# Transformer block on one core: the down projection of expert pairs 4 to 11 as three products of split operands

**Profile.** How to read it: one execution, slowest core, us unless ns; L and a number is a source line. 1 busy time by engine, 2 the same in 40 slices (tenths; PEclk the granted TensorE clock), 3 DMA queues, 4 the chain that set the end, 5 groups by cost and what they waited for, 6 DMA issues and landing times.

```text
span 271.8 us, 6009 instructions
## 1 busy us (share of the span) xinstructions
PE 233.3 (86%) x2264; PEld 160.8 (59%) x2278; DVE 181.9 (67%) x478; ACT 133.7 (49%) x217; POOL 125.7 (46%) x141
## 2 busy tenths in 40 slices
PE   5789099599869999999799999997898779999980
PEld 2456088366547757555477666654675646788860
DVE  3689817879885756996986659978846473453323
ACT  2556415633881568419844594188511842242211
POOL 4334501101833495353364873443537534867522
PEclk9999759959997999999999999999999999999997
DMA  7986142113671322343358414432556004718201
GB/s 159 221 172 115 27 95 73 23 27 103 204 251 39 100 97 50 86 128 94 77 176 267 123 36 98 128 95 61 158 194 195 0 10 126 207 56 251 99 0 40
DMA packets 40127, 30.30 MB, mean 111 GB/s; under 512 B 17786, under 2 KB 31138, under 8 KB 40098
## 3 DMA queue, kind: packets, MB, share of 16 engines
q1 hardware_dynamic: 39522, 29.58, 40.3%
q0 software_dynamic: 144, 0.26, 0.6%
q10 hardware_dynamic: 432, 0.07, 0.2%
HBM read 22.98 MB, written 1.31 MB: 89 GB/s over the span
## 4 chain that ended last, share of the span: by engine, by line
PE 39%; DVE 20%; SPq 12%; ACT 12%; issue 8%; POOL 5%; DMA 2%; POOLq 0%; ACTq 0%; DVEq 0%
PE y_ps L1235 6%; SPq L323 5%; PE gate_ps L1193 3%; DVE pair_sb L908 3%; PE gate_ps L1195 3%; PE gate_ps L1194 3%; DVE row_max L824 3%; PE score_ps L1212 3%; ACT pair_sb L659 2%; ACT L659 2%; SPq L375 2%; PE y_ps L1212 2%; PE work_a L1149 2%; SPq L295 2%; ACT x L558 2%
## 5 line engine op out<-in xcount | busy, mean ns | idle before, releaser
L474 POOL TENSOR_TENSOR pair_sb<-pair_sb,route_wide 128x512 f32<-128x512 f32 x64 | 81.8, 1285 | 76.5 <-DMA route_wide<-route_dram 28.3
L659 ACT ACTIVATE pair_sb<-gate_ps 128x512 f32<-128x512 f32 x64 | 38.2, 597 | 73.8 <-PE gate_ps L1195 72.8
L1235 PE MATMUL y_ps<-pair_sb,down_t 128*128 128x512 f32 x96 | 50.7, 610 | 0.0
L1193 PE MATMUL gate_ps<-x_hi,gu_hi 128*128 128x512 f32 x64 | 41.6, 650 | 6.6 <-ACT pair_sb L659 6.6
L908 DVE TENSOR_TENSOR pair_sb<-pair_sb,up_even 128x512 f32<-128x512 f32 x32 | 21.9, 685 | 32.4 <-ACT pair_sb L659 24.3
L908 DVE TENSOR_TENSOR pair_sb<-pair_sb,up_odd 128x512 f32<-128x512 f32 x32 | 21.8, 681 | 17.6 <-PE up_odd L1195 8.2
L1195 PE MATMUL gate_ps<-x_lo,gu_hi 128*128 128x512 f32 x64 | 25.4, 397 | 0.0
L1194 PE MATMUL gate_ps<-x_hi,gu_lo 128*128 128x512 f32 x64 | 25.4, 397 | 0.0
L1193 PEld LDWEIGHTS gate_ps<-x_hi,gu_hi 128*128 128x128 f32 x64 | 12.3, 192 | 21.9 <-ACT pair_sb L659 11.8
L835 DVE STREAM_TRANSPOSE probs_t<-probs 128x1024 f32<-128x1024 f32 x16 | 19.1, 1226 | 0.4 <-ACT probs L625 0.4
L824 DVE TENSOR_REDUCE row_max<-score_ps 128x8 f32<-128x512 f32 x28 | 17.9, 680 | 0.7 <-PE score_ps L1092 0.7
(11 more groups left out here) (218 smaller groups left out, 464.7 us busy)
## 6 DMA issues: line engine op xcount, KB each, us to landing
route_wide<-route_dram SPq DMA_DIRECT2D x128, 128.0 KB, 3.1
qk_parts<-qk_split SPq DMA_DIRECT2D x36, 68.0 KB, 2.0
carry_kept<-carry_kept SPq DMA_DIRECT2D x4, 514.0 KB, 4.0
heads_out<-in_L_attn_x SPq DMA_DIRECT2D x5, 256.0 KB, 4.1
pair_sb<-in_L_ffn_gate_up_proj SPq DMA_DIRECT2D x4, 256.0 KB, 6.5
route_wide<-in_L_ffn_gate_up_proj SPq DMA_DIRECT2D x4, 256.0 KB, 4.8
v_own<-v_rows SPq DMA_DIRECT2D x48, 18.0 KB, 1.9
x_sb<-in_L_attn_x SPq DMA_DIRECT2D x3, 256.0 KB, 3.9
```

The lines of the kernel that those rows point to most:

```text
L474: pool.tensor_tensor(hidden[:, p % HB, :], gated[:, n % GB, :], route_wide[:, n % RING, :], ALU.mult).then_inc(hidden_ready, 1)
L659: act.activation(silu_sb[:, p % 2, :], gate_ps[:], ACT.Silu).then_inc(silu_ready, 1)
L1193: pe.matmul(ps, w_hi, a_hi, start=start, stop=False)
L1235: pe.matmul(y_ps[:], down_t[:, p, :], hidden[:, p % HB, :], start=(p == 0), stop=(p == PAIRS - 1)).then_inc(down_done, 1)
```

**Starting point.**

- median of three runs: 276.95 us (273.88 to 278.51)
- profiled execution: its time, its span: 273.59 us, 271.8 us
- mean granted TensorE clock: 0.957 of full speed
- busy: TensorE, VectorE, ScalarE, GpSimd: 233.3, 181.9, 133.7, 125.7 us
- silu on ScalarE, 128x512 from PSUM: 64 times, 597 ns each
- multiplication by up on VectorE, 128x512: 64 times, 685 and 681 ns each
- routing multiplication on GpSimd, 128x512: 64 times, 1285 ns each
- TensorE idle ahead of the first gate product, waiting for silu: 6.6 us in 5 times
- last sequence's down, 128x256: two halves of one pair start: 0.43 us apart

**Reference program.**

```python
def reference(x, Wq, bq, Wk, bk, Wv, bv, Wo, bo, cls_w, cls_bias, gate_up, down_proj):
    x = x + _layernorm(_L0_attn_ref(_layernorm(x), Wq, bq, Wk, bk, Wv, bv, Wo, bo))   # 16 heads, band of +-16
    x = x + _layernorm(_L0_ffn_ref(_layernorm(x), cls_w, cls_bias, gate_up, down_proj))
    return x

# inside _L0_ffn_ref: softmax scores, the six best experts of each token, weights times 2.5
    out0 = x * zero_w
    def body(out, xs):
        Wgu, Wd, we = xs
        gate, up = jnp.split(x @ Wgu.T, 2, axis=-1)
        y = jax.nn.silu(gate) * up @ Wd.T
        return (out + we[:, None] * y, None)
```

**Modification.** Down of pairs 4 to 11 becomes three products, high by high, low weight by high value and high weight by low value. For these pairs ScalarE copies the weighted values as their high part (`high_hidden`) and VectorE subtracts it for the low part (`low_hidden`), both three slots after the pair's gate and up, into two slots for each part. The weights of these pairs are split in the opening as those of gate and up are. GpSimd's product is written over `gated`, which has seven slots where it had six, beside four of `hidden`.

```diff
--- before.py
+++ after.py
@@ -60,8 +60,10 @@
     STAGES = [(hf, gp) for gp in range(HG // 2) for hf in range(2)]
     NSTAGE = len(STAGES)
     OPENING_STAGES = [(hf, gp) for hf in range(2) for gp in range(HG // 2)]
-    GB, HB = 6, 4
+    GB, HB = 7, 4
+    FIRST_SPLIT, SPLITS, PARTS_KEPT = PAIRS // 4, PAIRS // 2, 2
     LAG = 5
+    SPLIT_LAG = 3
     RING = 8
     AHEAD = 2
     AT_ONCE = 3
@@ -109,7 +111,9 @@
         cls_sb, cls_t = sb("cls_sb", [EXPERTS, P]), sb("cls_t", [P, EXPERTS])
         cls_bias_sb = sb("cls_bias_sb", [P, EXPERTS])
         gu_hi, gu_lo = (sb(n, [P, PAIRS, 2, P], F32R) for n in ("gu_hi", "gu_lo"))
-        down_t = sb("down_t", [P, PAIRS, P])
+        down_t = sb("down_t", [P, PAIRS - SPLITS, P])
+        down_hi, down_lo = (sb(n, [P, SPLITS, P], F32R) for n in ("down_hi", "down_lo"))
+        hidden_hi, hidden_lo = (sb(n, [P, PARTS_KEPT, S], F32R) for n in ("hidden_hi", "hidden_lo"))
 
 
         x_sb = sb("x_sb", [P, TILES, P])
@@ -162,8 +166,8 @@
         route_t = sb("route_t", [ROUTED, S])
         route_wide = sb("route_wide", [P, RING, S])
         route_dram = nc.dram_tensor("route_dram", [ROUTED, S], F32).ap()
-        pair_sb = sb("pair_sb", [P, 2 + GB + HB, S])
-        silu_sb, gated, hidden = pair_sb[:, 0:2], pair_sb[:, 2:2 + GB], pair_sb[:, 2 + GB:]
+        pair_sb = sb("pair_sb", [P, 2 + GB, S])
+        silu_sb, gated = pair_sb[:, 0:2], pair_sb[:, 2:]
         y_t = k_f
         tail_sb = sb("tail_sb", [P, 2, TILES, P])
         ffn, ffn_n = tail_sb[:, 0], tail_sb[:, 1]
@@ -207,6 +211,7 @@
             "logits_done", "r_shift_ready", "r_exp_ready", "zero_w_ready", "route_ready", "route_turned",
             "route_t_ready"))
         route_out = sem("route_out")
+        hidden_hi_ready, hidden_lo_ready = map(sem, ("hidden_hi_ready", "hidden_lo_ready"))
         route_in = [sem(f"route_in_{r}") for r in range(RING)]
         gate_done, up_done, silu_ready, gated_ready, hidden_ready, down_done = map(sem, (
             "gate_done", "up_done", "silu_ready", "gated_ready", "hidden_ready", "down_done"))
@@ -220,12 +225,32 @@
                 return False, k - half
             return True, (k if k < half else k - DOWN_TURNS)
 
-        def turn_target(k, gu, down):
+        def split(p):
+            return FIRST_SPLIT <= p < FIRST_SPLIT + SPLITS
+
+        def splits_upto(e, p):
+            return e * SPLITS + min(max(p - FIRST_SPLIT, 0), SPLITS)
+
+        def whole_down(p):
+            return down_t[:, p if p < FIRST_SPLIT else p - SPLITS]
+
+        def has_low(k):
+            is_gu, n = turn_piece(k)
+            return is_gu or split(4 * n)
+
+        def lows(k):
+            return sum(has_low(i) for i in range(max(k, 0)))
+
+        def turn_target(k, high):
 
             is_gu, n = turn_piece(k)
             if is_gu:
-                return gu[:, 2 * n:2 * n + 2].rearrange("p a s m -> p (a s m)")
-            return down[:, 4 * n:4 * n + 4].rearrange("p a m -> p (a m)")
+                return (gu_hi if high else gu_lo)[:, 2 * n:2 * n + 2].rearrange("p a s m -> p (a s m)")
+            if split(4 * n):
+                at = 4 * n - FIRST_SPLIT
+                return (down_hi if high else down_lo)[:, at:at + 4].rearrange("p a m -> p (a m)")
+            at = 4 * n if n == 0 else 4 * n - SPLITS
+            return down_t[:, at:at + 4].rearrange("p a m -> p (a m)")
 
         def at_least(eng, signal, count):
 
@@ -244,7 +269,7 @@
         SLOTS = [*LATE, *EARLY]
         TURNED_PE = {(-6, 1): range(4, 12)}
         TURNED_ACT = {(-6, 1): range(4, 8), (-6, 2): range(8, 12)}
-        TURNED_DVE = {(-8, 2): range(0, 4), (-5, 0): range(8, 12)}
+        TURNED_DVE = {(-8, 2): range(0, 4), (-6, 2): range(4, 8), (-5, 0): range(8, 12)}
 
 
         SP_AT = dict(x_again=-7, parts=-3, values=(0, 1, 2, 3), values_second=(-6, -5, -4, -3), x=4, keep=7, store=7)
@@ -470,8 +495,7 @@
                 n = e * PAIRS + p
                 pool.wait_ge(route_in[n % RING], 32 * (n // RING + 1))
                 pool.wait_ge(gated_ready, n + 1)
-                at_least(pool, down_done, n + 1 - HB)
-                pool.tensor_tensor(hidden[:, p % HB, :], gated[:, n % GB, :], route_wide[:, n % RING, :],
+                pool.tensor_tensor(gated[:, n % GB, :], gated[:, n % GB, :], route_wide[:, n % RING, :],
                                    ALU.mult).then_inc(hidden_ready, 1)
 
             def tail_deviations(e):
@@ -551,7 +575,7 @@
 
                 if 0 <= n < TURNS:
                     act.wait_ge(turned, n + 1)
-                    act.activation(turn_target(n, gu_hi, down_t), turn_ps[n % 4][:], ACT.Copy).then_inc(turned_hi, 1)
+                    act.activation(turn_target(n, True), turn_ps[n % 4][:], ACT.Copy).then_inc(turned_hi, 1)
 
             def normalise(dst, src, r, sh, signal):
                 for j in range(TILES):
@@ -657,6 +681,15 @@
                 act.wait_ge(gate_done, n + 1)
                 at_least(act, gated_ready, n - 1)
                 act.activation(silu_sb[:, p % 2, :], gate_ps[:], ACT.Silu).then_inc(silu_ready, 1)
+
+            def high_hidden(e, p):
+                n, k = e * PAIRS + p, splits_upto(e, p)
+                act.wait_ge(hidden_ready, n + 1)
+                if p - PARTS_KEPT >= FIRST_SPLIT:
+                    act.wait_ge(down_done, n + 1 - PARTS_KEPT)
+                else:
+                    at_least(act, down_done, n + 1 - PARTS_KEPT - (PAIRS - SPLITS))
+                act.activation(hidden_hi[:, k % PARTS_KEPT], gated[:, n % GB, :], ACT.Copy).then_inc(hidden_hi_ready, 1)
 
             def take_y(e, a):
                 if e == LAST:
@@ -715,6 +748,9 @@
                                 silu(e, p)
                             if b is not None and slot == (-1 if late is not None else -3):
                                 high_x2(b)
+                        e, p = pair_of(slot - SPLIT_LAG, late, early)
+                        if phase == 2 and e is not None and split(p):
+                            high_hidden(e, p)
                         if front is not None and at == ACT_AT["first_norm"]:
                             first_norm(a)
                         if b is not None:
@@ -768,10 +804,10 @@
 
             def turned_low(n):
 
-                if turn_piece(n)[0]:
+                if has_low(n):
                     dve.wait_ge(turned_hi, n + 1)
-                    dve.tensor_tensor(turn_target(n, gu_lo, None), turn_ps[n % 4][:],
-                                      turn_target(n, gu_hi, None).bitcast(F32), ALU.subtract).then_inc(turned_lo, 1)
+                    dve.tensor_tensor(turn_target(n, False), turn_ps[n % 4][:],
+                                      turn_target(n, True).bitcast(F32), ALU.subtract).then_inc(turned_lo, 1)
 
             def statistics(st, m, tile):
                 for j in range(TILES):
@@ -904,9 +940,15 @@
                 n = e * PAIRS + p
                 dve.wait_ge(silu_ready, n + 1)
                 dve.wait_ge(up_done, n + 1)
-                at_least(dve, hidden_ready, n + 1 - GB)
+                at_least(dve, down_done, n + 1 - GB)
                 dve.tensor_tensor(gated[:, n % GB, :], silu_sb[:, p % 2, :], up_ps[p % 2][:],
                                   ALU.mult).then_inc(gated_ready, 1)
+
+            def low_hidden(e, p):
+                n, k = e * PAIRS + p, splits_upto(e, p)
+                dve.wait_ge(hidden_hi_ready, k + 1)
+                dve.tensor_tensor(hidden_lo[:, k % PARTS_KEPT], gated[:, n % GB, :],
+                                  hidden_hi[:, k % PARTS_KEPT].bitcast(F32), ALU.subtract).then_inc(hidden_lo_ready, 1)
 
             def tail_statistics(e):
                 turned_y, turned_last = (w[:].rearrange("p (j h) -> p j h", j=TILES) for w in (work_b, work_a))
@@ -964,6 +1006,9 @@
                                 gate_up(e, p)
                             if b is not None and slot == (-1 if late is not None else -3):
                                 low_x2(b)
+                        e, p = pair_of(slot - SPLIT_LAG, late, early)
+                        if phase == 2 and e is not None and split(p):
+                            low_hidden(e, p)
                         if b is not None:
                             if at == DVE_AT["divide"]:
                                 if late is not None:
@@ -1014,7 +1059,7 @@
             def turn_weights(n):
 
                 at_least(pe, turned_hi, n - 3)
-                at_least(pe, turned_lo, min(n - 3, GU_TURNS // 2))
+                at_least(pe, turned_lo, lows(n - 3))
                 is_gu, at = turn_piece(n)
                 if is_gu:
                     if at % (GU_TURNS // 2) == 0:
@@ -1206,34 +1251,48 @@
                 three_products(up_ps[p % 2][:], gu_hi[:, p, 1, :], gu_lo[:, p, 1, :], x2_hi[:], x2_lo[:],
                                True, True).then_inc(up_done, 1)
 
+            def down(e, p, ps, cols, stop):
+
+                n, k = e * PAIRS + p, splits_upto(e, p)
```

(27 more changed lines are left out.)

**Estimate beforehand.** TensorE was taken as the bound where the change acts: 3.9 + 0.6 us saved, about 2.0 + 0.6 given back, leaves 2 us, from 276.95 to 275.0 us. The range was 270.0 to 281.0.

**Effect.** The changed kernel took 280.70 us in the median (279.35 to 282.62), the kernel before 275.41 us beside it (273.39 to 278.51): 5.3 us more, or 1.019 times as long by the medians. The forecast was 275.0 us. Beside the experiments the kernel before was run seven times more (275.64 us in the median, 273.72 to 277.51), and their ratios are to these runs.

What follows compares the result with a forecast made beforehand.

Steps and rivals of the forecast that it cites:

- The step that failed: Late half: VectorE and ScalarE have room for seven of eight split pairs' subtractions (0.69 us) and copies (0.60 us).
- Room on an average: Late half: VectorE busy 23.0 of 35 us and ScalarE 20.7 us, so both have room for seven more.
- TensorE's saving: Down of split pairs: 0.16 us saved each, 3.9 us at most for 24 pairs of the first three sequences.
- the eight of the last sequence: Last sequence, working in halves of 256 columns: its eight split pairs give between 0 and 1.3 us.
- the estimate of 0.10 to 0.14: Last sequence's down: six short products, 0.10 to 0.14 us each, replace two float32 products of 0.43 us.
- The eighth pair: End of early half, VectorE busy 22.4 of 25 us: 0.7 us in each of three sequences, 2 us given back.
- the opening: Opening: two extra weight splits cost up to 1.4 us, partly in an idle gap; 0.6 us in the sum.
- The way to slower that was named: Copy, subtraction delay silu, gating; gate's bank holds TensorE: 24 pairs lose 0.3 us each, 282 us; over 2% slower 0.18.

**Why the prediction was wrong.**

**The main cause.** The new subtraction on VectorE reads two operands from SBUF, and it did not run side by side with GpSimd's routing product, which reads SBUF as well: whichever came second was held until the other had ended. The subtraction took 0.68 us alone and up to 1.81 us where such an operation of GpSimd was running (29.0 us for 32 in place of 22), and the 64 products went from 1285 to 1404 ns in the mean. In two of the three sequences such a held subtraction stands ahead of the residual sum and the second norm, and others stand ahead of the routing of the next sequence, for which TensorE waited 6.5 us in place of 2.4. With 30 of the 32 subtractions replaced by an operation of the same 0.68 us, in the same place, that reads one operand from SBUF, the kernel took 272.3 us in place of 280.7, and the three stretches that had grown by 7.3 us (second half of a sequence's pairs, beside attention, norms and routing of the next: the late halves) gave 7.0 of it back. By the Trainium skill, "SBUF — State Buffer", section "SBUF: two separate sides", this is an exclusive lock on a shared pair of ports, taken for a whole instruction, against which a VectorE instruction with two SBUF inputs stands when GpSimd reads SBUF. The trace agrees for operations on 128x512 numbers: a subtraction that began 0.07 us after a product of 1.27 us ended 0.55 us after it, 1.75 us in all. It doesn't agree for GpSimd's 128x4 operations of 1.0 us, which read SBUF too: six subtractions began during one and still took 0.68 to 0.69 us. By the Trainium skill, "SBUF — State Buffer", section "Who interferes with whom", `tensor_reduce` never contends on this chip; here 30 reductions took 665 to 686 ns each.

**The step that failed.** The prediction put seven of the eight subtractions of a sequence at nothing, because VectorE had idle time in the late half, priced each at 0.69 us by one of the same shape and type, the split of x2, and gave back 2 us for the eighth of three sequences alone. The seven cost about 7.5 us in three late halves, by the run that leaves them out, and 7.0 of it is the collision. The subtraction they were priced by has a quiet place: its four records are 684 to 693 ns. The place matters because GpSimd is busy with a product for 1.29 us of each pair. The trace of the kernel before had rows that showed it. One VectorE operation of the routing, with two operands in SBUF, takes 0.32 us once and 0.88 us three times (shortest, median, longest in ns):

```profile
L878 DVE TENSOR_TENSOR r_score<-r_exp,r_inv x4: 324/882/884, 57.4 to 216.9; 128x160 f32<-128x160 f32 x4
```

and on the timeline its long record ends with GpSimd's product:

```profile
161.10 1.29 POOL L474 TENSOR_TENSOR pair_sb<-pair_sb,route_wide 128x512 f32<-128x512 f32 x1 [0.26 <-PE y_ps L1235]
...
161.69 0.88 DVE L878 TENSOR_TENSOR r_score<-r_exp,r_inv 128x160 f32<-128x160 f32 x1
```

GpSimd ends at 162.39, the operation at 162.57. A sum along the rows just before it (`r_sum`), which reads one SBUF operand, ran at 161.12 inside the same product and took its 0.32 us.

**Room on an average.** The prediction let seven subtractions into the late half because VectorE was busy 23.0 of 35 us there. (That stretch began 11 us before the late half; in the half itself it was 18.7 of 27.2 us, much the same share.) As to VectorE's own time that was right: with the one-operand stand-in the late halves took about 0.55 us more in sum than with nothing there. What the share of busy time didn't show is what GpSimd does while VectorE is idle.

**TensorE's saving.** It was put at 3.9 us for 24 pairs and 0 to 1.3 us for the eight of the last sequence. With the copies and subtractions left out and the three products kept, the late halves, which hold 21 of the 24 pairs, were 2.0 us shorter than before. So about half of the 3.9 us reached the path; where the rest went wasn't separated. In the last sequence, where TensorE alone sets the rate, a split pair took 2.11 or 2.12 us in place of 2.26, and from the silu of pair 8 to that of pair 15 it took 14.49 us in place of 15.51 in the runs without the collision, and 15.19 with it. The products of 256 columns follow each other 0.11 to 0.12 us apart, inside the estimate of 0.10 to 0.14. These rows are of the changed kernel, near 260 us (the second half of y lies in the bank named `score_ps`):

```profile
259.73 0.28 PE L1261 MATMUL y_ps<-hidden_hi,down_hi 128*128 128x256 f32 x1
259.84 0.28 PE L1262 MATMUL y_ps<-hidden_hi,down_lo 128*128 128x256 f32 x1
259.95 0.28 PE L1263 MATMUL y_ps<-hidden_lo,down_hi 128*128 128x256 f32 x1
260.07 0.28 PE L1261 MATMUL score_ps<-hidden_hi,down_hi 128*128 128x256 f32 x1
```

With the one-operand stand-in, ScalarE's copies and VectorE's time paid, the kernel took 272.29 us, 0.987 of the kernel before. That run doesn't make the low parts, so it is a price and not a usable kernel: without the collision the change would be faster by about 1.3%.

**The eighth pair and the opening.** The 2 us given back for the subtraction at the end of the early half (the first eight pairs of a sequence) didn't come: the early halves took 27.84, 27.32 and 27.44 us against 27.95, 27.30 and 27.30. For the opening 0.6 us were given back, and the first silu of the experts came 0.4 us later; but in the five profiled kernels with this same opening it came anywhere from 56.7 to 58.8 us, against 58.35 before, so no run shows what the two extra splits cost. In the first early half two shifts cancel: its first two slots were 1.4 us longer in the changed kernel, and its last one 1.4 us shorter (3.69 for 5.09 us). Three other runs with the same opening have the first two slots as short as before, so they aren't laid to the splits.

**The way to slower that was named.** The prediction saw silu and the gating product delayed and gate's single bank holding TensorE up, at 282 us. The time is close and the mechanism isn't it: TensorE's wait for silu ahead of the first gate product stayed at 6.6 us in 5 times, and the gating products kept their 0.68 us. ScalarE's copies cost 1.8 us in the late halves, seen by leaving them out in one profiled execution; the medians don't show it. Moving one subtraction from ahead of the residual sum to behind it brought 1.8 us of the 5.3 in the median. It shortened two late halves by 1.2 and 1.0 us. The third it made 1.4 us longer: there the sum waited 2.2 us for the load of x, and TensorE 4.3 us for the subtraction behind it.

**Left open.** The third late half of the changed kernel ran at a granted clock of 0.94, and the one with the subtraction moved at 0.95, where all others had 1.00, full speed. In both TensorE had just stood idle for a subtraction, 1.7 us until 216.3 us with the clock halved from 217.9, and 4.3 us until 213.6 with the clock halved from 213.9, so the dip may follow from that; but with the one-operand stand-in TensorE stood idle for 1.5 us in the same way once and kept its full clock, so it isn't shown. How much of that half's growth of 1.8 us is the clock's was not separated.

**What to carry to other kernels.**

Before an elementwise operation with two SBUF operands is put on VectorE, look at what GpSimd does at that moment: where it runs a long product from SBUF, the two take turns, and whatever waits for either waits for both. Price such an operation by its longest record and not by its median, and look in the trace of before for VectorE operations of one shape whose shortest and longest times differ much and whose long records end just behind a GpSimd instruction. A subtraction that takes one operand from PSUM, as the gating product does, should keep out of it, and so should one on an engine that isn't VectorE; neither was tried here. When a step is moved behind another, look at what that other one waits for: here it was a load.

**What the hardware showed that was not expected.**

On 128x512 numbers a VectorE operation with two SBUF operands and a GpSimd product do not share the rate, they take turns: a VectorE subtraction of 0.68 us took 1.75 us behind a GpSimd product, and the product went from 1.28 to 1.60 us when the subtraction had started about 0.2 us earlier:

```profile
169.97 0.69 DVE L950 TENSOR_TENSOR hidden_lo<-pair_sb,hidden_hi 128x512 fp32r<-128x512 f32 x1
170.19 1.59 POOL L498 TENSOR_TENSOR pair_sb<-pair_sb,route_wide 128x512 f32<-128x512 f32 x1 [2.28 <-DVE pair_sb L944]
```

The median of the 32 subtractions is 685 ns. Operations of the same size with one operand in SBUF showed nothing of it: of 64 gating products of the changed kernel and 30 reductions none took over 0.69 us, though 12 and 10 of them began while a routing product had over 0.2 us to go.

Nor is every GpSimd instruction in the way for as long as its record says. This subtraction began while a 128x4 power on GpSimd, which reads SBUF, had 0.6 us to go, and kept its time, as five more did:

```profile
100.50 1.01 POOL L474 TENSOR_TENSOR a_rstd<-a_var,minus_half 128x4 f32<-128x4 f32 x1 [1.58 <-DVE x_neg L825]
...
100.92 0.69 DVE L950 TENSOR_TENSOR hidden_lo<-pair_sb,hidden_hi 128x512 fp32r<-128x512 f32 x1
```
